# Softmax self-attention in one block, with its first stacks made by the engines

## The chip, the cores and the metric

The kernel runs on one core of a Trainium2 chip. The metric is the device time of one execution in microseconds: the median of three runs for the kernel before. A core has five engines that run side by side and meet at semaphores: PE (TensorE, matrix products and transposes; PEld is its weight load), DVE (VectorE), ACT (ScalarE), POOL (GpSimd) and SP (SyncE, which here issues DMAs). Each engine works through its own list of instructions in order.

## The reference

A four-layer decoder on x of 2 x 512 x 128, all in 4-byte floats. Every layer normalises x, adds a self-attention, then a cross-attention to 32 context rows, then a feed-forward part. Self-attention has 16 heads of 8 channels. Three of the four are softmax attentions: layer 0 (silu on q, k and v, a scale by head, causal), layer 2 (plain, not causal) and layer 3 (rotary angles on q and k, causal). Layer 1 has squared scores and no softmax. In short:

```python
q, k, v = [split_heads(norm(x) @ W) for W in (Wq, Wk, Wv)]   # 16 heads of 8
scores = einsum('bhqd,bhkd->bhqk', q, k) * scale              # causal in layers 0, 1, 3
out = einsum('bhqk,bhkd->bhqd', softmax(scores), v)
x = x + merge(out) @ Wo
```

## The kernel before

One instruction block follows another, with a barrier of all engines between them. A softmax layer has three: self_attention_project (norm, transposes, the projection, and on DVE the work on q and k: sums of squares and scaling in layer 0, rotation in layer 3, nothing in layer 2), softmax_heads, and self_attention_out.

Tokens lie in 8 tiles of 128, four to a batch. Four heads make a group: groups 0 to 3 are batch 0, groups 4 to 7 batch 1. Two groups make a pair p of 0 to 3; qk holds a pair's q and k side by side, 128 columns a tile. So that two-byte products give four-byte accuracy, each q and k is split into three two-byte parts (high, mid, low) and six part products are stacked along the contraction axis: 6 x 8 rows, then columns for the shift, 64 in all (PARTS, SHIFT, STACK). Stacked and transposed they lie in kT and qT, three slots for pairs 0 to 3.

How kT and qT are filled: for each pair PE transposes q and k (turn, L1054) into banks 2 to 5, ACT casts the high part (L1261), DVE subtracts (L1274), ACT casts the mid part (L1263), DVE subtracts the low part (L1277). SP stores the parts to DRAM, each to its repeated places (store_part, L983), waits for all six stores of the pair, and reads the stacks back with four loads (lay_out, L990). scores() for the first step of a group waits for its pair's loads (laid_out). Rows 48 to 63 of each half of kT hold ones and of qT zeros, filled in the setup block (L2849 on DVE, L2841 on POOL).

The scores are computed twice. First, a step at a time, for the maxima: scores (L1081, with the mask products L1085 in causal layers) into a ring of three PSUM banks, reduced by DVE (maxima, L1187); 12 steps a group in causal layers, 16 in layer 2. POOL turns a group's maxima into three parts (make_shift, L1017 to L1021) and writes them beside the query stack that it makes itself out of qk (stack_queries, L1002 to L1008). PE transposes that stack (shifted_T, L1065), ACT copies it (copy_shifted, L1164) to q2T, and PE computes the scores a second time, transposed and shifted (scores_T, L1100). ACT takes exponentials out of banks 2 to 5 (weights, L1158), POOL masks them in causal layers (L1034), PE multiplies with the values (values, L1118), and the output is copied by ACT (L1168), transposed by PE (output_T, L1128) into the ring and divided by DVE (finish, L1197 and L1199).

Order: PE does all scores of group 0 and AHEAD (8 or 10) of group 1, then the transposes for q2T of group 0 and the first scores_T. Then tensor_group runs for g in 0 to 7 in steps u of 1 to 8: in steps 1 to 3 the remaining score steps of group g + 1, from step 4 on the first AHEAD of group g + 2, at step 6 the transposes for q2T of group g + 1. ACT, DVE and POOL follow the same steps. A ring bank is filled again when the item three places before has been read (wait_emptied), in the order that ring_order writes out.

## Time and profile before

| | us |
|---|---|
| median of 3 runs | 1112.74 (1111.33 to 1113.52) |
| profiled execution, device time | 1105.84 |
| its span | 1104.1 |
| PE busy | 747.5 (68%) |
| DVE busy | 613.5 (56%) |
| ACT busy | 477.9 (43%) |
| POOL busy | 337.7 (31%) |

The span is cut into stages that follow each other: each layer's self-attention, cross-attention and feed-forward part, separated by barriers. The share of busy time over the whole span therefore says little of one stage. A stage is read from its own rows: when an engine starts, how long it sat idle before, and what ended that idle time (the name behind the arrow).

### The profile page before, as it was taken

Reading aid. Unit: us, or ns where it says so; the run is one execution under the profiler, and the core shown is the slowest. Engines: PE = TensorE matmul, PEld = TensorE weight load, DVE = VectorE, ACT = ScalarE, POOL = GpSimd, SP = SyncE. Lnnn points to the kernel's source line nnn. Section 1 sums busy time; section 2 is a strip of 40 time slices with the busy share of each in tenths; the row PEclk is TensorE's granted clock in tenths of the full one; section 3 lists DMA queues with packets and bytes.
Section 4 is the critical chain, followed back from the end, with each engine's and each line's share of the span. In section 5 each row is a group of like instructions: output and inputs, shape, how many; then the busy total and the mean of one; then the engine's idle time right before and its main releaser. Section 6 shows DMA issues by size and latency. Waiting matters only on the chain. (4 is left out here: it accounts for less than half of the span.)

```text
span 1104.1 us, 15088 instructions
## 1 busy us (share of the span) xinstructions
PE 747.5 (68%) x5170; PEld 442.3 (40%) x5170; DVE 613.5 (56%) x1514; ACT 477.9 (43%) x718; POOL 337.7 (31%) x658
## 2 busy tenths in 40 slices
PE   3179846699317778899983888863447986726660
PEld 1145423545103336667772122241224543526660
DVE  6667556520785544411123788557856755656673
ACT  2237713231029964332213277832233772308661
POOL 4327635200113202100004122120043762347563
PEclk9559987799658999799996599995566998958885
DMA  8240000000000000101102400000015000226732
GB/s 305 56 145 30 2 1 1 1 1 0 0 1 1 1 1 1 40 29 39 38 9 75 126 30 1 1 1 1 1 48 153 30 2 1 71 70 167 171 115 76
DMA packets 33484, 50.74 MB, mean 46 GB/s; under 512 B 4164, under 2 KB 22596, under 8 KB 33064
## 3 DMA queue, kind: packets, MB, share of 16 engines
q1 hardware_dynamic: 31432, 45.81, 13.2%
q0 software_dynamic: 1984, 4.07, 2.0%
q8 instruction: 38, 0.62, 0.2%
q14 instruction: 30, 0.25, 0.1%
HBM read 37.34 MB, written 12.52 MB: 45 GB/s over the span
## 5 line engine op out<-in xcount | busy, mean ns | idle before, releaser
L1187 DVE TENSOR_REDUCE l_attn_maxes<-psum 128x1 f32<-128x512 f32 (+2 forms) x320 | 183.3, 630 | 67.2 <-PE psum L1085 45.4
L1158 ACT ACTIVATE l_attn_probs<-psum 128x1024 f32<-128x1024 f32 (+1 forms) x192 | 147.5, 814 | 44.8 <-PE psum L1100 44.6
L1081 PE MATMUL psum<-heads_kT,heads_qT 64*128 64x512 bf16 (+3 forms) x384 | 108.1, 370 | 48.0 <-DMA heads_kT<-l_attn_stacks 39.1
L138 POOL TENSOR_TENSOR rstd<-var_eps,minus_half 128x4 f32<-128x4 f32 x24 | 24.7, 1027 | 271.8 <-DVE var_eps L124 271.8
L1118 PE MATMUL psum<-l_attn_probs,l_attn_v_now 128*32 128x512 f32 (+3 forms) x768 | 84.7, 513 | 9.8 <-POOL l_attn_probs L1034 8.3
L146 PE MATMUL psum<-constants,x_normed 128*128 128x128 f32 x96 | 30.1, 449 | 85.7 <-DVE x_normed L129 85.6
L1100 PE MATMUL psum<-l_attn_q2T,heads_kT 64*128 64x512 bf16 (+3 forms) x384 | 67.4, 347 | 10.3 <-ACT l_attn_probs L1158 5.7
L1984 DVE SCALAR_TENSOR_TENSOR l_ffn_acc<-psum,l_ffn_gates,l_ffn_acc 128x128 f32<-128x128 f32 x64 | 18.0, 344 | 92.7 <-PE psum L1967 92.7
L156 ACT COPY x_normed_T<-psum 128x512 f32<-128x512 f32 x24 | 14.1, 586 | 126.1 <-PE psum L146 126.1
L1034 POOL TENSOR_SCALAR_AFFINE_SELECT l_attn_probs<-l_attn_probs 128x256 f32<-128x256 f32 x128 | 51.0, 409 | 47.4 <-ACT l_attn_probs L1158 46.4
L1081 PEld LDWEIGHTS psum<-heads_kT,heads_qT 64*128 64x128 bf16 x384 | 32.2, 99 | 78.3 <-DMA heads_kT<-l_attn_stacks 39.9
L1976 ACT ACTIVATE l_ffn_hT<-psum 128x1024 f32<-128x1024 f32 x32 | 32.8, 1024 | 67.7 <-PE psum L1954 67.7
L1967 PEld LDWEIGHTS psum<-l_ffn_w,l_ffn_hT 128*128 128x128 f32 x512 | 58.3, 192 | 3.3 <-issue 3.3
L1954 PE MATMUL psum<-x_normed_T,l_ffn_w 128*128 128x512 f32 x128 | 59.0, 617 | 0.9 <-DVE l_ffn_probs L2037 0.9
L1967 PE MATMUL psum<-l_ffn_w,l_ffn_hT 128*128 128x128 f32 x512 | 58.3, 275 | 0.0
L146 PEld LDWEIGHTS psum<-constants,x_normed 128*128 128x128 f32 x96 | 16.9, 176 | 97.6 <-DVE x_normed L129 91.9
L1164 ACT COPY l_attn_q2T<-psum 128x1024 bf16<-128x1024 bf16 x24 | 24.3, 1011 | 66.9 <-PE psum L1065 66.9
L1100 PEld LDWEIGHTS psum<-l_attn_q2T,heads_kT 64*128 64x128 bf16 x384 | 19.9, 94 | 80.3 <-ACT l_attn_probs L1158 42.3
L1085 PEld LDWEIGHTS psum<-ident_halves_bf,mask_halves_bf 64*128 64x128 bf16 x512 | 42.4, 105 | 18.6 <-issue 7.2
L1085 PE MATMUL psum<-ident_halves_bf,mask_halves_bf 64*128 64x64 bf16 x512 | 49.6, 205 | 0.0
L734 DVE TENSOR_TENSOR l_attn_probs<-l_attn_probs,constants 128x256 f32<-128x256 f32 x64 | 28.8, 456 | 34.0 <-ACT l_attn_probs L663 32.8
L663 ACT ACTIVATE l_attn_probs<-psum 128x1024 f32<-128x1024 f32 (+3 forms) x64 | 42.5, 704 | 4.1 <-PE psum L590 3.1
(340 smaller groups left out, 1630.5 us busy)
## 6 DMA issues: line engine op xcount, KB each, us to landing
l_ffn_w_up<-in_l_up SPq DMA_DIRECT2D x31, 256.0 KB
l_attn_stacks<-l_attn_split SPq DMA_DIRECT2D x24, 192.0 KB, 3.4
heads_qT<-l_attn_stacks SPq DMA_DIRECT2D x24, 192.0 KB
heads_kT<-l_attn_stacks SPq DMA_DIRECT2D x24, 192.0 KB
l_ffn_w<-in_l_w SPq DMA_DIRECT2D x16, 256.0 KB, 2.7
l_ffn_w_down<-in_l_down SPq DMA_DIRECT2D x31, 129.0 KB, 4.1
l_attn_stacks<-l_attn_split SPq DMA_DIRECT2D x24, 128.0 KB, 3.6
constants<-in_consts SPq DMA_DIRECT2D x1, 1782.0 KB, 7.8
```

What stands on the lines that cost most here:

```text
L146: last = pe.transpose(core.bank[t // TPB][:, (t % TPB) * P:(t % TPB + 1) * P], core.xn[:, t, :], core.ident)
L663: act.activation(probs[kt % 2][:, 2 * pair:2 * pair + 2, q_from:SEQ], src, ACT.Exp if softmax else ACT.Square, scale=cfg.scale).then_inc(e ...
L1034: pool.affine_select(at, at, [[0, 2], [1, P]], ALU.is_ge, 0.0, base=0, channel_multiplier=-1)\
L1081: last = pe.matmul(out, heads_of(qT, g, h // 2, half)[:, qt * P:(qt + 1) * P], heads_of(kT, g, h // 2, half)[:, 0:width], start=True, stop ...
L1085: last = pe.matmul(out[:, at:at + STACK], core.mask_halves[rows_of(half), part, :], core.ident_halves[rows_of(half), :], start=False, stop ...
L1100: last = pe.matmul(core.bank[2 + 2 * (u % 2) + half][:, 0:SEQ - q_from], heads_of(kT, g, pair, half)[:, kt * P:(kt + 1) * P], q2T[g % 2][r ...
L1118: last = pe.matmul(core.bank[6][32 * h:32 * h + 32, q_from:SEQ], v_now[g % 2][:, kt, h, :], probs[(g * TPB + kt) % 3][:, h, q_from:SEQ], s ...
L1158: act.activation(probs[(g * TPB + kt) % 3][:, 2 * pair:2 * pair + 2, q_from:SEQ], core.psum[:, b0:b0 + 2, 0:SEQ - q_from], ACT.Exp, scale= ...
L1187: dve.tensor_reduce(maxes[g % 2][:, qt, heads[0]:heads[-1] + 1:2], ring_bank(item)[:, 0:len(heads) * width].rearrange("p (h w) -> p h w", ...
L1954: last = pe.matmul(core.bank[2 + 2 * (c % 2) + b], w1[p][:, c * P:(c + 1) * P], core.xnT[:, b * SEQ:(b + 1) * SEQ], start=True, stop=True)
L1967: last = pe.matmul(core.bank[6 + b][:, t * P:(t + 1) * P], hT[p][:, c, at:at + P], w2[p][:, c * D:(c + 1) * D], start=c == 0, stop=c == C - 1)
L1976: act.activation(hT[p][:, c, :].rearrange("p (b s) -> p b s", b=BATCH), core.psum[:, 2 + 2 * (c % 2):4 + 2 * (c % 2), :], ACT.Gelu).then_i ...
```

## The change

For the three softmax layers self_attention_project and softmax_heads become one block, softmax_attention. Layer 1 keeps the old path.

- Setup: the fills of kT and qT leave the setup block. In layer 0 POOL fills slots 1 and 2, as four-byte words, behind its part of the norm.
- DVE finishes q and k of batch 0 only; batch 1 is finished in three pieces behind steps 2, 4 and 6 of group 0. The sums of squares of layer 0 are made for both batches ahead, by a product and a tree of additions on contiguous columns instead of a reduction over strided ones.
- Pair 0's kT and qT don't go through DRAM. POOL makes the query stack (as before, for its later use too), DVE makes the parts of a key stack and ACT their repeats. PE transposes both for group 0 into banks 6 and 7, and ACT copies them to kT and qT. Group 1's are transposed into the ring behind the scores of group 0, and DVE copies them.
- Pair 1 is turned and split ahead of the scores; pairs 2 and 3 are turned in group 1, steps 1 and 4, through a ring bank. The three go through DRAM as before.
- Only 3 scores of group 1 precede the first q2T transposes; the others of the first AHEAD follow the first scores_T.
- ACT loads the table of the exponentials ahead of the first q2T copy. POOL's stack makes two repeats of the high part with one instruction.
- Some semaphores share a name.

```diff
-    STACKED, LAYOUTS = 4, 4
-    FILLS = 6
+    BEFORE_Q2, TURN_AT = 3, {1: 2, 4: 3}
+    STACKED, LAYOUTS = 3, 4
+    FILLS = 7
...
+            order = [("scores", 0, i) for i in range(S)] + [("k", 1, 0), ("q", 1, 0)]
+            order += [("scores", 1, i) for i in range(BEFORE_Q2)] + [("q2", 0, 0)]
+            order += [("scores", 1, i) for i in range(BEFORE_Q2, AHEAD)]
...
+                    if g == 1 and u in TURN_AT:
+                        order.append(("turn", TURN_AT[u], 0))
...
+        def sum_squares(dve, link, b):
...
+            link(dve.tensor_tensor(scratch[:, :], flat[:, of(b)], flat[:, of(b)], ALU.mult))
+            for half in (DH // 2, DH // 4):
+                link(dve.tensor_tensor(squares[:, :, 0:half, :], squares[:, :, 0:half, :],
+                                       squares[:, :, half:2 * half, :], ALU.add))
+            link(dve.tensor_tensor(total, squares[:, :, 0, :], squares[:, :, 1, :], ALU.add))
...
+        def stack_keys(dve, link, half):
+
+            src, to, left = channels(0, 1, half), stack_of(key_stack, half), key_rest[half][:, :, :, :]
+            first, second, third = [to[:, :, at, :].rearrange("p (t a) d -> p t a d", t=TPB) for at in (0, 3, 5)]
+            dve.tensor_copy(first, src).then_inc(key_part.handle, 1)
+            dve.wait_ge(key_part.handle, key_part.at(2 * half + 1))
+            link(dve.tensor_tensor(left, src, first, ALU.subtract))
+            dve.tensor_copy(second, left).then_inc(key_part.handle, 1)
+            dve.wait_ge(key_part.handle, key_part.at(2 * half + 2))
+            dve.tensor_tensor(third, left, second, ALU.subtract).then_inc(stack_k.handle, 1)
+
+        def repeat_keys(act, half):
+
+            to = stack_of(key_stack, half)
+            act.wait_ge(key_part.handle, key_part.at(2 * half + 1))
+            act.copy(to[:, :, 1:3, :], spread(to[:, :, 0, :], 2, 2)).then_inc(stack_k.handle, 1)
+            act.wait_ge(key_part.handle, key_part.at(2 * half + 2))
+            act.copy(to[:, :, 4, :], to[:, :, 3, :]).then_inc(stack_k.handle, 1)
...
+            engine.tensor_copy(places(high), thrice(high)).then_inc(done.handle, 1)
...
+        def first_T(pe):
+
+            pe.wait_ge(filled.handle, filled.at(5))
+            pe.wait_ge(stack_k.handle, stack_k.at(2 * STACKED))
+            transpose_stacks(pe, two_bytes(core.bank[6]), key_stack, 0, first_ps)
+            pe.wait_ge(stack_q.handle, stack_q.at(2 * STACKED))
+            transpose_stacks(pe, two_bytes(core.bank[7]), stack[0], 0, first_ps)
+
+        def second_T(pe):
+
+            for item, a in ((("k", 1, 0), key_stack), (("q", 1, 0), stack[0])):
+                wait_emptied(pe, item)
+                transpose_stacks(pe, two_bytes(ring_bank(item)), a, 1, ring_full)
...
+                if g == 0:
+                    pe.wait_ge(first_copied.handle, first_copied.at(2))
+                elif g == 1:
+                    pe.wait_ge(second_copied.handle, second_copied.at(2))
+                else:
+                    pe.wait_ge(laid_out[g // 2 % 3].handle, laid_out[g // 2 % 3].at(LAYOUTS * 16))
...
+                if g == 1 and u in TURN_AT:
+                    turn(pe, TURN_AT[u])
...
+                if g == 1 and u in TURN_AT:
+                    take_high(act, TURN_AT[u])
+                if g == 1 and u - 1 in TURN_AT:
+                    take_mid(act, TURN_AT[u - 1])
...
+        def copy_second(dve):
+            for item, to in ((("k", 1, 0), kT), (("q", 1, 0), qT)):
+                wait_filled(dve, item)
+                dve.tensor_copy(to[:, 0, 1, :, :], two_bytes(ring_bank(item))).then_inc(second_copied.handle, 1)
...
+                if g == 0 and u in (2, 4, 6):
+                    finish_heads(dve, link, 1, u // 2 - 1)
+                if g == 1 and u in TURN_AT:
+                    take_rest(dve, TURN_AT[u])
+                if g == 1 and u - 2 in TURN_AT:
+                    take_low(dve, TURN_AT[u - 2])
...
+                norm_tensor(core, pe)
+                project(pe)
+                turn(pe, 1)
+                first_T(pe)
                 for i in range(S):
                     scores(pe, 0, i)
-                for i in range(AHEAD):
+                second_T(pe)
+                for i in range(BEFORE_Q2):
                     scores(pe, 1, i)
                 shifted_T(pe, 0)
                 scores_T(pe, 0, 0)
+                for i in range(BEFORE_Q2, AHEAD):
+                    scores(pe, 1, i)
...
+                norm_scalar(core, act)
+                evacuate(act)
+                for half in range(2):
+                    repeat_keys(act, half)
+                take_high(act, 1)
+                copy_first(act)
+                take_mid(act, 1)
+                act.preload_act_table_set("exp_and_others")
...
+                for n in range(3):
+                    finish_heads(dve, link, 0, n)
+                wait_ready(dve, 0)
+                for half in range(2):
+                    stack_keys(dve, link, half)
+                take_rest(dve, 1)
                 for i in range(S):
                     maxima(dve, 0, i)
+                    if i == 2:
+                        take_low(dve, 1)
+                copy_second(dve)
...
-                    link(pool.memset(core.qT[at, :, :, :, :], 0.0))
...
-                    dve.memset(core.kT[at, :, :, :, :], 1.0).then_inc(made, 1)
```

## Rows read from the trace of the kernel before

**Rows 1.** timeline (start us, us, engine, line; [idle before]), PE's first scores
```profile
58.55 0.10 PEld L1081 LDWEIGHTS psum<-heads_kT,heads_qT 64*128 64x128 bf16 x1 [13.35 <-DMA heads_kT<-l_attn_stacks]
...
608.04 0.13 PEld L1081 LDWEIGHTS psum<-heads_kT,heads_qT 64*128 64x128 bf16 x3 [13.92 <-DMA heads_kT<-l_attn_stacks]
...
831.61 0.10 PEld L1081 LDWEIGHTS psum<-heads_kT,heads_qT 64*128 64x128 bf16 x1 [12.65 <-DMA heads_kT<-l_attn_stacks]
```

**Rows 2.** windows: us, PE PEld DVE ACT POOL busy, clock, DMA, GB/s
```profile
58.55:70.00 11.45, 10.80 (x92) 6.85 (x92) 10.08 (x20) 0.20 (x1) 1.27 (x5) 0.50 0.48 143
855.00:864.00 9.00, 8.13 (x108) 4.57 (x108) 7.19 (x15) 6.79 (x12) 7.02 (x23) 1.00 0.05 12
97.00:98.00 1.00, 1.00 (x19) 0.83 (x16) 0.60 (x1) 0.43 (x2) 0.72 (x3) 1.00 0.07 29
```

**Rows 3.** timeline, ACT in L0: first exponentials
```profile
72.12 3.35 ACT L1158 ACTIVATE l_attn_probs<-psum 128x1024 f32<-128x1024 f32 x4
...
77.39 1.24 ACT L1158 ACTIVATE l_attn_probs<-psum 128x512 f32<-128x512 f32 x2 [1.92 <-PE psum L1100]
```

**Rows 4.** source line L1164, L0 and L2: ns min/median/max, starts
```profile
L1164 ACT COPY l_attn_q2T<-psum x8: 1012/1013/1014, 69.8 to 132.5; 128x1024 bf16<-128x1024 bf16 x8
...
L1164 ACT COPY l_attn_q2T<-psum x8: 1006/1006/1012, 624.3 to 708.1; 128x1024 bf16<-128x1024 bf16 x8
```

**Rows 5.** timeline, setup block and first norm
```profile
1.30 0.57 SPq L2832 DMA_DIRECT2D constants<-in_consts  x1
...
8.65 5.18 DVE L2849 MEMSET heads_kT<- 32x6144 bf16 x1 [1.34 <-issue]
...
15.19 0.87 DVE L119 BATCH_NORM_STATS2 bn_stats<-x_resid 128x6 f32<-128x128 f32 x4 [0.53 <-PEq L2828]
```

**Rows 6.** page, DMA issues: KB each, us to landing
```profile
constants<-in_consts SPq DMA_DIRECT2D x1, 1782.0 KB, 7.8
```

**Rows 7.** timeline, POOL in L2: first cast, what follows both halves
```profile
594.24 0.39 POOL L1002 CAST l_attn_stack<-l_attn_qk 128x128 bf16<-128x128 f32 x1
...
600.56 0.29 POOL L1026 COPY l_attn_v_now<-l_attn_v 128x128 f32<-128x128 f32 x1
```

**Rows 8.** source line L1005: ns min/median/max
```profile
L1005 POOL TENSOR_TENSOR l_attn_rest<-l_attn_qk,l_attn_stack x24: 468/488/918, 44.8 to 888.8; 128x128 f32<-128x128 f32 x24
```

**Rows 9.** timeline, PE in L0: eight transposes
```profile
68.74 1.02 PE L1065 MATMUL psum<-ident_bf,l_attn_stack 128*128 128x128 bf16 x8
```

**Rows 10.** timeline, DVE in the projections of L0 and L3
```profile
25.30 2.07 DVE L242 TENSOR_TENSOR l_attn_scratch<-l_attn_qk 128x1024 f32<-128x1024 f32 x1 [5.22 <-ACT l_attn_v L335]
...
37.58 0.23 DVE L294 TENSOR_SCALAR l_attn_norm<-l_attn_norm 128x128 f32<-128x128 f32 x1
...
39.48 1.97 DVE L307 TENSOR_TENSOR l_attn_qk<-l_attn_qk,l_attn_factor 128x1024 f32<-128x1024 f32 x1
...
807.62 1.29 DVE L284 TENSOR_TENSOR l_attn_scratch<-l_attn_qk,constants 128x512 f32<-128x512 f32 x2 [4.56 <-ACT l_attn_v L335]
...
808.95 1.22 DVE L286 TENSOR_TENSOR l_attn_qk<-l_attn_qk,constants 128x1024 f32<-128x1024 f32 x1
```

**Rows 11.** timeline, ACT in L2: batch 0's last evacuation
```profile
588.96 0.27 ACT L335 ACTIVATE l_attn_v<-psum 128x128 f32<-128x128 f32 x1
```

**Rows 12.** lines by form, DVE: busy us, mean ns, idle before
```profile
L2529 DVE COPY l_ffn_block_x<-psum 128x512 f32<-128x512 f32 x6 | 4.1, 682 | 1.0 <-PE psum L2431 1.0
```

**Rows 13.** timeline, DVE in L0, group 1
```profile
84.19 3.22 DVE L1187 TENSOR_REDUCE l_attn_maxes<-psum 128x1 f32<-128x512 f32 x6 [0.53 <-PE psum L1085]
```

**Rows 14.** timeline, PE in L0: first score of group 4
```profile
94.46 0.22 PE L1081 MATMUL psum<-heads_kT,heads_qT 64*128 64x128 bf16 x1
```

**Rows 15.** timeline, SP in L0
```profile
43.70 3.95 SPq L983 DMA_DIRECT2D l_attn_stacks<-l_attn_split  x6
...
49.12 1.65 SPq L990 DMA_DIRECT2D heads_qT<-l_attn_stacks  x2
...
89.35 1.55 SPq L990 DMA_DIRECT2D heads_qT<-l_attn_stacks  x2
```

333 lines of the change are left out of this document (229 added, 104 removed).

## The prediction

> **What bounds the kernel now.** The change touches the three softmax self-attention layers (L0, L2 and L3 by the layer's number) and the setup block. I read first what ends PE's longest waits. In all three layers the first score matmul comes after 12.65 to 13.92 us of an empty weight-load queue, and a DMA into heads_kT ends each of these waits, 39.9 us together [rows 1]. So a round trip through DRAM bounds the start of each layer: split on the engines, store, lay out again. Next I read the pace behind it. Once the groups run, one stretch of 9 us has PE busy 8.13, DVE 7.19, ACT 6.79 and POOL 7.02 at a granted clock of 1.00: no engine is free, and they wait for each other in turn through three ring banks. Between the first score and the first exponentials PE is busy 10.80 of 11.45 us at a granted 0.50, the 1.2 GHz level [rows 2]. So a step taken out ahead of the first score is a gain in full, and a step put into the groups costs nearly its length. The change does both. The last view is ACT in L0: after the first score at 58.55 come the q2T copy at 69.8, the first exponential at 72.12 and the fifth step's at 77.39 [rows 3, 4], that is 11.3, 13.6 and 18.8 us later.
>
> **Setup.** Removed: the fills of kT (the second ends on DVE at 13.83) and of qT on POOL. The next block's norm starts at 15.19, 1.36 later. Without them DVE waits for the constants, issued at 1.30 and landed 7.8 later [rows 5, 6], so at 9.1, or 9.7 counted from the end of the issue. With the same 1.36 of casts and barrier the norm starts at 10.5 to 11.0: gain 4.4. The fills of slots 1 and 2 move to POOL in L0, behind the norm; the columns are two thirds as many, and POOL has nothing else to do until batch 0 is ready. I price them at nothing; their cover is the DVE work priced next.
>
> **Up to the first score.** New: batch 0 alone is finished, POOL makes the first query stack from it, PE transposes, ACT copies, scores start. POOL's two halves took from 594.24 to 600.56, 6.3 us, in L2 [rows 7]. The new form has one repeat of two places for two repeats, so the same columns. One of its subtractions takes 468 to 918 ns, median 488 [rows 8]: the long ones stand beside DVE's work on SBUF. There is such work in the new form too, so I keep 6.3; without any of it some 1.0 less. Behind POOL come 8 transposes, 1.02 at the low clock [rows 9], and a copy of 1024 columns on ACT, 1.01 [rows 4]; with 0.1 of handing over that is 8.4 us from "batch 0 ready" to the first score. The key stack lies beside POOL's 6.3: six DVE operations of about 0.3 (a quarter of the 1.22 of 1024 columns [rows 10]) with ACT's four repeats between them, under 3 us, then k's transposes and copy, 2 more. It costs nothing while POOL takes over 5.
>
> The Trainium skill ("SBUF — State Buffer", section "Who interferes with whom") says that a DVE instruction with two SBUF inputs, or in a two-port mode, and a GpSimd instruction that reads SBUF shut each other out for a whole instruction. The subtraction's row agrees in kind (918 against 488). By the rule taken at its worst POOL would wait for all of DVE's key parts, and each layer would start about 1 us later, 3 us in all.
>
> When batch 0 is ready: L0's sums start at 25.30 on DVE. Now they are two strided passes of 1024 columns a batch, about 2.0 each; then a contiguous product and a tree of 512, 256 and 128. A contiguous 1024-column operation takes 1.22 in L3 [rows 10], so I take 3.0 a batch, 6.0 for both: 31.3. The small operations of a batch take 1.9 (37.58 to 39.48) and the scaling 1.22 where it took 1.97: ready at 34.4, where now both batches end at 41.45 [rows 10]. First score 42.8 instead of 58.55: gain 15.7 (13.5 if these operations stay as slow as now). L2: batch 0's last evacuation ends at 589.23 [rows 11], first score 597.65 instead of 608.04: 10.4. L3: rotation starts at 807.62 and takes 1.29 + 1.22 + 1.22, ready at 811.5 [rows 10], first score 819.9 instead of 831.61: 11.7. Sum of starts with the setup: 4.4 + 15.7 + 10.4 + 11.7 = 42.2 us. A block's barrier goes in each layer too; it is inside these gaps.
>
> **Group 0.** Behind the first 12 scores (16 in L2) PE now makes 16 transposes and DVE two copies of 1024 two-byte columns out of PSUM. No row shows such a copy: 512 four-byte columns out of PSUM take 0.68 [rows 12], 1024 in SBUF 1.22 [rows 10]. I take 1.1 each, nearest to the same column count. With take_low (0.7, as for 512 columns) DVE has 2.9 us more here, and 1 us of waiting for k's transposes and for the next score. Only 3 scores of group 1 now precede the q2 transposes, and the table load in the 1.3 us between the q2T copy and the first exponential is made earlier; so that exponential comes 14.6 after the first score in L0 (13.6 now), but 5 more scores (7 in L2) stand ahead of the second one in PE's queue. Step by step at the low clock: second exponential at 17.8, fifth step's near 22.8 against 18.8, so 4.0 us late in L0 and L3 (3 to 5). In L2 the same count gives 3.3, since its DVE had more idle time here.
>
> The Trainium skill ("VectorE: DVE Perf Modes", section "Why PSUM operands drop a tier") caps a two-byte copy out of PSUM at two elements a cycle. By it each copy would take an estimated 0.66, and the three layers together would be 2.6 us faster. No row of this trace shows it.
>
> The finishing of batch 1 goes into group 0 on DVE, behind steps 2, 4 and 6: three pieces, 3.1 us in L0, 3.7 in L3 [rows 10]. DVE has gaps in group 0, since PE is slow there; I take 1.2 of it, bounds 0 and 3.7.
>
> **Group 1.** Steps 1 and 4 get a turn each: four transposes (under 1.0, [rows 9]), an ACT copy and a cast of 512 columns (half of 1.01 and a little, 0.6 each), two DVE subtractions (0.7 each), and one of three ring banks. In step 1 ACT takes the turned bank only after the output copy, which waits for PE's last values; DVE waits in order for ACT, the maxima behind it wait for DVE, and the scores of step 3 on PE for these. I count 2.0 us by the end of step 3. Then pair 2's layout: DVE's last maximum of step 3 of group 1 ends near 86.15 (the third of six from 84.19 [rows 13]); pair 2's first score is at 94.46 [rows 14]; 8.3 us lie between. Needed: take_low 0.7; two stores at 0.66 (3.95 for 6) and 1.5 from the last issue's end to the layout's start; and 8 from a layout's issue at 89.35 to the last traffic in 97:98 [rows 2, 15]. That is 11.5, so PE stands 3.2 us at step 4 of group 2, less what other delays have paid of it by then; turn 3's 1.5 to 2 are paid inside it. So 2.0 + 3.2, say 5.3, for L0 and L3 each (2 if delays are caught up and the data is in time, 9 if all adds up). L2's groups are longer, 12.0 us against 9.0 [rows 4], so its layout lands in time; its turns cost 4.5 (2.5 to 7). Pair 1's layout is asked for 5.5 us after the first score, lands by 14 and is wanted past 17: nothing. Pair 3's has three groups: nothing. On SP, pair 0's six stores and four loads vanish and those of pairs 2 and 3 move behind group 1; nothing else is queued there.
>
> **Sum.** Gains 42.2. Costs: L0 and L3 4.0 + 1.2 + 5.3 = 10.5 each, L2 3.3 + 4.5 = 7.8, together 28.8. Net 13.4 us. The profiled execution took 1105.84 (span 1104.1), so 1092.4 for it; the median of the runs is 1112.74, 6.9 more, so 1099.3 for the median.
>
> **Rivals.** (a) The delays are caught up. DVE's 7.19 and ACT's 6.79 of 9 us [rows 2] leave some 2 us a group for five more groups, and if PE's queue doesn't hold the others up, only about half of the 28.8 stays: net 28, 1085. For it: idle gaps in each group. Against: PE at 8.13 of 9, in order. (b) Slower: PE's clock. In L0 the granted clock is 0.50 through the whole score phase although PE is 94% busy [rows 2]. If the new gaps in groups 0 and 1 hold it there for one more group in each layer, that group's 8.1 us of PE take 16: at least 7.4 more a layer, 22 in all, 1121. It decides from 4.5 us more a layer. Against: the fifth step's exponential now comes 5.3 us after the first, so the slow stretch is short. (c) The change doesn't bring the first score forward as far: if POOL's stack with its hand-overs is as long as today's round trip (13 us instead of 8.4), 14 us of gain go, and it is 1113.
>
> **Chances.** My forecast 0.58, (a) 0.22, (b) 0.12, (c) 0.08. About 0.2%, 2.2 us, is what a measurement of this kernel can tell from no change. My case and (a) are faster; of (c), which straddles no change, 0.05 is the same, 0.02 faster and 0.01 slower: faster 0.82, same 0.05, slower 0.13. With all costs at their low ends the time is 1082, at their high ends about 1117; the range reaches to (a) and (c) and leaves out (b): 1083 to 1113.
>
> **What would show it.** The first score at about 38 us in L0 (setup included), and no DMA ahead of PE's first score in any layer. A gap of PE at step 4 of group 2 in L0 and L3, ended by a DMA into heads_kT, and none in L2. A granted clock of 1.00 by the end of group 0. Five scores between the first and the second step of group 0. The forecast is wrong if POOL's first stack takes over 9 us, if that DMA gap is missing, or if the groups behind it don't run at the 9.0 and 12.0 us of now.

## The result and the profile after

The changed kernel takes 1091.87 us (median of 4 runs, 1091.27 to 1092.54) where the kernel before takes 1112.03 (4 runs, 1109.89 to 1113.52). The ratio is 0.9820, with a 95% interval of 0.9802 to 0.9838: 20.2 us less. The forecast was 1099.3 in a range of 1083 to 1113. The profiled execution took 1091.82 (span 1090.1), 14.0 less than that of before; the prediction's sum was 13.4.

The gain comes from the starts and is partly given back in the groups. In the table "start" runs from a layer's first BATCH_NORM_STATS2 to its first score, "groups" from there to the end of the last addition to the residual, "setup" up to layer 0's first BATCH_NORM_STATS2. All are read from the times in the traces. The second traces are those of two later runs of the same kernels, told of below.

| us | setup | L0 start | L0 groups | L2 start | L2 groups | L3 start | L3 groups | everything else |
|---|---|---|---|---|---|---|---|---|
| before | 15.2 | 43.4 | 90.4 | 28.1 | 118.0 | 33.4 | 88.6 | 687.0 |
| before, second trace | 15.2 | 42.8 | 90.4 | 28.3 | 119.0 | 33.6 | 88.5 | 691.0 |
| after | 10.7 | 30.4 | 98.2 | 18.5 | 125.4 | 20.8 | 98.0 | 688.1 |
| after, second trace | 10.7 | 29.2 | 96.8 | 16.5 | 123.7 | 22.2 | 99.4 | 685.6 |

So the three starts give 35 to 37 us, the setup 4.5, and the groups take 22 to 25 back.

**The starts.** PE's first scores in the trace of after, L0, L2 and L3 (start us, us, engine, line, tiles; in brackets the idle time before and what ended it). They answer [rows 1]:

```profile
41.07 0.10 PEld L1239 LDWEIGHTS psum<-heads_kT,heads_qT 64*128 64x128 bf16 x1 [1.37 <-ACT heads_qT L1354]
...
588.80 0.13 PEld L1239 LDWEIGHTS psum<-heads_kT,heads_qT 64*128 64x128 bf16 x3 [1.37 <-ACT heads_qT L1354]
...
809.37 0.10 PEld L1239 LDWEIGHTS psum<-heads_kT,heads_qT 64*128 64x128 bf16 x1 [1.37 <-ACT heads_qT L1354]
```

Where a DMA ended 12.65 to 13.92 us of idle time, ACT's copy of the query stack now ends 1.37. Ahead of it in L0 lie POOL's query stack and the start of the norm, read from the timelines of DVE and POOL of after; they answer [rows 5] and [rows 7]:

```profile
9.32 0.29 DVE L3101 CAST mask_halves_bf<-constants 128x256 bf16<-128x256 f32 x1 [9.32 <-DMA constants<-in_consts]
...
10.66 0.87 DVE L120 BATCH_NORM_STATS2 bn_stats<-x_resid 128x6 f32<-128x128 f32 x4 [0.54 <-PEq L3085]
...
13.18 5.10 DVE L130 TENSOR_SCALAR x_normed<-x_resid,mean_var,rstd 128x128 f32<-128x128 f32 x8
24.77 1.23 DVE L1027 TENSOR_TENSOR l_attn_scratch<-l_attn_qk 128x1024 f32<-128x1024 f32 x1 [6.49 <-ACT l_attn_v L1331]
```

```profile
14.44 1.80 POOL L1451 MEMSET heads_qT<- 32x2048 f32 x1
16.30 1.83 POOL L1451 MEMSET heads_kT<- 32x2048 f32 x1
18.19 1.84 POOL L1451 MEMSET heads_qT<- 32x2048 f32 x1
20.08 1.80 POOL L1451 MEMSET heads_kT<- 32x2048 f32 x1
...
33.78 0.52 POOL L1090 CAST l_attn_stack<-l_attn_qk 128x128 bf16<-128x128 f32 x1 [9.44 <-DVE l_attn_qk L1048]
...
38.82 0.29 POOL L1148 COPY l_attn_v_now<-l_attn_v 128x128 f32<-128x128 f32 x1
```

The wait for the constants ends at 9.32, where 9.1 to 9.7 was forecast, and the norm starts 4.5 us earlier. But the eight operations that write x_normed take 5.10 us. In the same layer of before they took 2.36, in its timeline of DVE:

```profile
17.71 2.36 DVE L129 TENSOR_SCALAR x_normed<-x_resid,mean_var,rstd 128x128 f32<-128x128 f32 x8
```

The only thing beside them that is new is POOL's four fills, which the prediction had priced at nothing.

**The groups.** Windows of after in L0: between the first score and the first q2T copy, then groups 0, 1, 2 and 3, each from its q2T copy to the next (us, busy time of PE, PEld, DVE, ACT and POOL with the number of instructions, granted clock, DMA share, GB/s). The first and the last line answer [rows 2]:

```profile
41.07:52.36 11.29, 9.87 (x90) 6.82 (x90) 9.52 (x18) 1.75 (x2) 1.67 (x6) 0.50 0.31 82
52.36:64.07 11.71, 10.02 (x95) 4.97 (x96) 8.44 (x17) 6.02 (x9) 4.31 (x14) 0.60 0.06 24
64.07:76.69 12.62, 10.24 (x119) 5.68 (x118) 9.96 (x19) 9.04 (x14) 7.94 (x21) 1.00 0.26 67
76.69:89.70 13.01, 9.73 (x111) 5.12 (x110) 7.69 (x16) 6.82 (x10) 7.38 (x21) 0.87 0.45 130
89.70:98.40 8.70, 8.28 (x111) 4.43 (x110) 7.12 (x15) 6.60 (x10) 6.44 (x21) 1.00 0.20 77
```

Groups 0, 1 and 2 took 10.5, 8.8 and 8.8 us before, by the same distances. Groups 1 and 2 hold most of the loss. What PE waits for there, in the timelines of PE and SP of after, L0; the first line answers [rows 14], the SP lines [rows 15]:

```profile
84.74 0.23 PE L1239 MATMUL psum<-heads_kT,heads_qT 64*128 64x128 bf16 x1 [2.33 <-DMA heads_kT<-l_attn_stacks]
85.74 1.09 PE L1286 MATMUL psum<-constants,l_attn_oT 128*128 128x128 f32 x4 [0.16 <-DVE l_attn_maxes L1402]
```

```profile
69.34 4.30 SPq L996 DMA_DIRECT2D l_attn_stacks<-l_attn_split  x6
75.11 1.55 SPq L1003 DMA_DIRECT2D heads_qT<-l_attn_stacks  x2
76.70 1.43 SPq L1003 DMA_DIRECT2D heads_kT<-l_attn_stacks  x2
```

Pair 2's layout is asked for at 75.11 and its first score runs at 84.74, 9.6 us later; 2.33 us of that PE stands. Right behind it four transposes take 1.09 us that take 0.63 elsewhere: the granted clock has fallen. In L3 of the same trace there is next to no wait for the layout (0.03 us), but one for DVE's subtraction a group earlier, and the clock falls behind that one. PE's timeline of after in L3:

```profile
839.47 0.39 PE L1239 MATMUL psum<-heads_kT,heads_qT 64*128 64x512 bf16 x1 [1.28 <-DVE l_attn_remains L1383]
```

The window behind it (columns as above; clock 0.63, with DMA busy at 0.66):

```profile
839.40:844.00 4.60, 4.53 (x37) 2.24 (x37) 2.83 (x6) 2.38 (x4) 3.00 (x9) 0.63 0.66 171
```

Group 1 of L3 takes 14.6 us there and group 2 9.2, so that the layout is in time.

### The profile page after: what moved, and what is told of

The parts are those of the page before. It is cut to its first block and busy times, and to the rows that moved or that the text cites. A ratio compares the mean times of both kernels' runs of the same rounds, so it can differ in the third digit from the quotient of the medians.

```text
span 1090.1 us, 15255 instructions
## 1 busy us (share of the span) xinstructions
PE 761.9 (70%) x5245; PEld 448.8 (41%) x5254; DVE 609.5 (56%) x1540; ACT 484.6 (44%) x730; POOL 333.0 (31%) x639
## 5 line engine op out<-in xcount | busy, mean ns | idle before, releaser
L1239 PE MATMUL psum<-heads_kT,heads_qT 64*128 64x512 bf16 (+3 forms) x384 | 108.3, 375 | 22.5 <-DVE l_attn_maxes L1402 10.5
L139 POOL TENSOR_TENSOR rstd<-var_eps,minus_half 128x4 f32<-128x4 f32 x24 | 24.6, 1025 | 277.8 <-DVE var_eps L125 277.8
L1276 PE MATMUL psum<-l_attn_probs,l_attn_v_now 128*32 128x512 f32 (+3 forms) x768 | 87.7, 530 | 8.0 <-POOL l_attn_probs L1156 6.5
L147 PE MATMUL psum<-constants,x_normed 128*128 128x128 f32 x96 | 30.4, 453 | 84.9 <-DVE x_normed L130 84.7
L1258 PE MATMUL psum<-l_attn_q2T,heads_kT 64*128 64x512 bf16 (+3 forms) x384 | 70.7, 351 | 8.5 <-ACT l_attn_q2T L1358 4.2
L157 ACT COPY x_normed_T<-psum 128x512 f32<-128x512 f32 x24 | 14.1, 585 | 130.0 <-PE psum L147 130.0
L2665 PE MATMUL psum<-l_ffn_xT,l_ffn_w_up 128*128 128x128 f32 x248 | 37.5, 316 | 7.5 <-DMA l_ffn_w_up<-in_l_up 6.2
```

Of the source, the lines that this page charges most:

```text
L147: last = pe.transpose(core.bank[t // TPB][:, (t % TPB) * P:(t % TPB + 1) * P], core.xn[:, t, :], core.ident)
L1239: last = pe.matmul(out, heads_of(qT, g, h // 2, half)[:, qt * P:(qt + 1) * P], heads_of(kT, g, h // 2, half)[:, 0:width], start=True, stop ...
L1258: last = pe.matmul(core.bank[2 + 2 * (u % 2) + half][:, 0:SEQ - q_from], heads_of(kT, g, pair, half)[:, kt * P:(kt + 1) * P], q2T[g % 2][r ...
L1276: last = pe.matmul(core.bank[6][32 * h:32 * h + 32, q_from:SEQ], v_now[g % 2][:, kt, h, :], probs[(g * TPB + kt) % 3][:, h, q_from:SEQ], s ...
L2665: last = pe.matmul(products(bank)[:, chunk(i, c)], w_up[:, up_at(s) + i, at:at + P], xT[s % 2][:, i * P:(i + 1) * P], start=True, stop=True)
```

## The experiments

The theory after the traces: the engine-built stacks carry the gain; of the price, one part is POOL's fills beside x_normed, another is pair 2, which reaches PE late in L0 and L3 unless PE is held up a group earlier. The rivals are with each run. "Ratio" is to the kernel before on the same chip. Runs of one kernel scatter by some 0.5% around their median here, so differences of less than some 4 us between two variants are read from stages of the traces and not from the medians.

**The two kernels again.** The changed kernel unaltered:

> The changed kernel once more, unaltered, beside the two that follow and on the same chip. Theory: what differs between two executions of one program here is where TensorE's granted clock falls: the projection of L2 took 7.42 us in the changed kernel's trace and 6.02 in two variants that don't touch it, and the wait for the layout in L3 was there in some and not in others. So the stages that the change doesn't touch differ by 1 to 3 us between its two traces, the sum of groups 1 and 2 in L0 and L3 is nearly the same (25.6 and 23.8 us before; 24 to 26 now) whichever of the two waits shows, and the median lies between 1088 and 1092. Rival: the two traces agree within 0.5 us in every stage; then the differences of 1 to 3 us seen between variants in untouched stages belong to their edits.

Measured: 1087.63 us (1083.93 to 1089.69), ratio 0.9776 (0.9755 to 0.9797), a little better than in the first comparison and 0.4 us under the range that was expected. The second trace (1085.79) differs from the first by 6 us, as the table shows: L2's projection takes 6.0 us for 7.4, the clock doesn't fall in L2's group 1 (15.4 us for 17.5), and now L3 waits for the layout too. PE's timeline of the second trace, L0 and L3:

```profile
82.40 0.23 PE L1239 MATMUL psum<-heads_kT,heads_qT 64*128 64x128 bf16 x1 [1.61 <-DMA heads_kT<-l_attn_stacks]
...
846.95 0.23 PE L1239 MATMUL psum<-heads_kT,heads_qT 64*128 64x128 bf16 x1 [2.85 <-DMA heads_kT<-l_attn_stacks]
```

Groups 1 and 2 together: L0 25.6 and 23.7 us in the two traces, L3 23.8 and 26.4, where they took 17.7 before. The theory holds for the stages: where the clock falls is not the same in every execution, and it moves 1 to 3 us from stage to stage. Whether that is the execution or the chip isn't shown, since it isn't on record on which chip the first trace was taken.

The kernel before, unaltered:

> The kernel before once more, unaltered, for a second trace of it. Its traced execution took 1105.84 us, while its other runs lie between 1103.9 and 1114.8 with medians of 1110.7 to 1112.5; against that one trace the changed kernel's two traces are 14.0 and 20.1 us shorter, against the medians 20 to 25. Theory: the first trace of before was a fast one by where the granted clock fell, in stages that the change doesn't touch or ahead of the first scores; a second one takes about 1111, its norm-to-first-score stretches and its stages outside the three layers together are some 5 us longer than in the first, and its groups run at the same 8.8 and 12.3 us. Rival: the second trace takes within 1.5 us of 1105.84, so that runs without a trace are longer by themselves, or the difference lies inside the groups of the three layers, where the change was priced.

Measured: 1112.97 us (10 runs), ratio 1.0001 (0.9985 to 1.0018); the traced execution took 1110.49. Of the 4.7 us between its span and that of the first trace 4.0 lie in "everything else", 1.1 in L2's groups (one group of 12.3 instead of 11.3), and L0 is 0.6 shorter. The part of the theory on the starts was wrong: they differ by 0.6 at most. So the first trace of before was a quick one in stages that the change doesn't touch.

**The fills.** POOL waits for x_normed before it fills:

```diff
                 if not core.tails_filled:
+                    pool.wait_ge(core.sig("ln_xn").handle, core.sig("ln_xn").at(TILES))
                     for half in range(2):
```

> Edit: in L0 POOL's four fills of slots 1 and 2 wait until DVE has written all of x_normed. Theory: these fills, priced at nothing in the prediction, are what stretches DVE's eight x_normed operations in L0 from 2.36 us (before) to 5.10 us; with the fills behind them the eight take 2.4 us again, PE's projection starts about 2.7 us earlier, the first score of L0 comes at about 38.4 instead of 41.07, and the whole is 2.7 us shorter than the changed kernel: about 1089.1 against its 1091.9 median. The fills then end near 23 and the small memsets near 26, so DVE's first product over batch 0 (now 24.77, then about 22) may be held by up to 0.9 us, which makes the low end of the gain 1.8. Rival: x_normed is slow for another reason (x or the statistics come late, the setup's casts), then the eight stay at about 5 us and the time at 1091.9; or the fills, moved on, hold up DVE's sums by as much as they held up x_normed, then the first score stays within 0.5 us of 41.07.

Measured: ratio 0.9792 (0.976 to 0.9825). DVE's timeline in L0, and POOL's fourth fill:

```profile
13.25 2.36 DVE L130 TENSOR_SCALAR x_normed<-x_resid,mean_var,rstd 128x128 f32<-128x128 f32 x8
21.39 1.23 DVE L1027 TENSOR_TENSOR l_attn_scratch<-l_attn_qk 128x1024 f32<-128x1024 f32 x1 [5.79 <-ACT l_attn_v L1331]
```

```profile
21.30 1.80 POOL L1452 MEMSET heads_kT<- 32x2048 f32 x1
```

x_normed is back at 2.36, L0's start is 26.95 us instead of 30.4 and 29.2: 2.3 to 3.5 less, as expected. DVE's product over batch 0 runs wholly beside a fill and takes the same 1.23 as without one. The whole can't be told from the changed kernel.

The fills back in the setup block, all three slots:

```diff
+                for half in range(2):   # DVE, ahead of the wait for the constants; POOL likewise with qT and 0.0
+                    dve.memset(core.kT[at, :, :, :, :], 1.0).then_inc(made, 1)
                 dve.wait_ge(loaded, 32)
```

> Edit: undoes the setup part: kT's and qT's tails are filled in the setup block again, all three slots, on DVE and POOL, and POOL fills nothing in L0. Theory: the norm of L0 starts 4.5 us later (15.2 instead of 10.7) but x_normed takes 2.4 us instead of 5.1 and the projection isn't held up, so the first score of L0 is only 1.0 to 1.6 us later (42.1 to 42.7 instead of 41.1) and the whole 1 to 1.6 us slower than the changed kernel in the same job: of the 4.4 us that the prediction gave to the setup about 3 were lost again in the same block. Rival: the fills cost little where they stand now, then the first score comes 4 us or more later (45) and the whole is 4 us slower.

Measured: 1090.97 us, ratio 0.9808 (0.9791 to 0.9825), 3.3 us above the changed kernel on the same chip. The first score of L0 comes at 42.75, 1.7 and 2.9 us later than in the two traces of after, x_normed takes 2.54. So the removal from the setup is worth 1.7 to 2.9 us and not 4.4: between the theory's 1.0 to 1.6 and the rival's 4. The 3.3 us of the medians are nearer to the rival, but such a difference isn't told from medians here.

**The first stacks.** Pair 0 through DRAM again (the core of the edit; the second transposes and copies go too, POOL fills all three slots, and the counters of the signals follow):

```diff
-                first_T(pe)
+                turn(pe, 0)          # then turn(pe, 1), as before
...
-                    repeat_keys(act, half)
+                take_high(act, 0)
...
-                for p in range(1, GROUPS // 2):
+                for p in range(GROUPS // 2):
```

> Edit: undoes the part of the change that builds the first stacks on the engines: pair 0 is turned, split, stored and laid out through DRAM like the other pairs, ahead of pair 1; everything else of the new block stays (batch 0 finished first, tree of sums, fills in L0, turns in group 1, no key stack, no second copies in group 0). It prices the two halves of the gain ahead of the first score apart. Theory: from batch 0 ready to the first score it took 17.1 us by DRAM in the kernel before and 7.4 us in the changed one, so each first score comes 9 to 10 us later (L0 about 50.5 instead of 41.1), while group 0 loses 16 transposes and two DVE copies, worth about 1 to 2 us: the whole 22 to 27 us slower than the changed kernel, 1114 to 1119, that is no faster than before: the earlier finishing of batch 0 alone is eaten by the new work in groups 0 to 2. Rival: without the stacks the groups run as before, and the earlier finishing of batch 0 (7.7 us in L0, 2 to 4 in the others) and the setup stay as a gain: 1100 to 1105.

Measured: 1117.77 us, ratio 1.0060 (1.0036 to 1.0085): slower than before, as the theory had it. The traced execution is the slowest of the ten, at 1123.75. PE's timeline in L0 up to the first score:

```profile
35.39 1.97 PE L1192 MATMUL psum<-constants,l_attn_qk 128*128 128x128 f32 x8 [6.99 <-DVE l_attn_qk L1048]
52.13 0.26 PE L1236 MATMUL psum<-heads_kT,heads_qT 64*128 64x128 bf16 x1 [14.77 <-DMA heads_kT<-l_attn_stacks]
```

From batch 0 ready to the first score it is 16.7 us, with the stacks 7.3 in both traces of after. The three starts sum to 100.4 us, with the stacks to 69.7 and 67.9. (1.7 us of L0's are the larger fills: x_normed takes 6.81.) The groups sum to 319.8, as in after (321.6 and 319.8): the first exponential comes 1.0 us earlier without the transposes and copies of group 0, as the theory had added, but nothing of it is left at the end of the groups (L3's group 1 takes 16.7 us with the clock at 0.50 for 10 of them). So all of the gain is the stacks', and the rest of the change by itself doesn't pay for what it costs in the groups.

The repeats by DVE instead of ACT:

```diff
+            dve.tensor_copy(to[:, :, 1:3, :], spread(to[:, :, 0, :], 2, 2)).then_inc(stack_k.handle, 1)
...
+            dve.tensor_copy(to[:, :, 4, :], to[:, :, 3, :]).then_inc(stack_k.handle, 1)
...
-                    repeat_keys(act, half)
```

> Edit: undoes the part of the change in which ACT makes the repeats in the first key stacks; DVE makes them itself, between its casts (four more DVE operations of about 0.3 us, two of 256 and two of 128 two-byte columns). Theory: the key stack lies beside POOL's query stack, which takes 5.1 us in L0 (33.78 to 38.88) and ends last; the key stack, 2.9 us now, becomes about 4.1, and the key transposes and copy (2.0 us more) still end before the query's. So the first scores come as now (28.4 us after batch 0's evacuation in no layer later by more than 0.3), and the whole stays within 2 us of 1091.9: the repeats by ACT are worth nothing measurable. Rival: the longer work of DVE on SBUF holds up POOL's stack by an operation or two, or pushes the key copy on ACT into the query copy's way; then the first score is 0.7 to 1.5 us later in each layer and the whole 2 to 4.5 us slower.

Measured: 1087.94 us, ratio 0.9808 (0.9754 to 0.9863). In L0 PE waits 2.85 us instead of 1.89 for the key stack, and the first score comes 7.45 us behind batch 0 where it came 7.3. PE's timeline in L0:

```profile
32.31 1.12 PE L1194 MATMUL psum<-constants,l_attn_qk 128*128 128x128 f32 x4 [7.11 <-DVE l_attn_qk L1048]
36.27 1.01 PE L1201 MATMUL psum<-ident_bf,l_attn_key_stack 128*128 128x128 bf16 x8 [2.85 <-DVE l_attn_key_stack L1124]
39.76 0.29 PE L1241 MATMUL psum<-heads_kT,heads_qT 64*128 64x128 bf16 x1 [1.10 <-ACT heads_qT L1356]
```

The theory holds: PE still waits for POOL's stack behind the key stack, and the repeats by ACT are worth 0.1 to 0.3 us a layer.

**Group 0.** The old order in PE's queue:

```diff
-    BEFORE_Q2, TURN_AT = 3, {1: 2, 4: 3}
+    BEFORE_Q2, TURN_AT = AHEAD, {1: 2, 4: 3}
```

> Edit: the query transposes of group 0 and its first transposed scores stand behind all 8 (10 in L2) scores of group 1 in PE's queue, as in the kernel before, instead of behind 3. It prices the term 'group 0 lag' of the prediction (4.0 us late in L0 and L3, 3.3 in L2 at the fifth step's exponential; the trace shows 1.4, 2.2 and 1.8 us). Theory: the new order itself costs nothing, the lag is the 16 transposes and two copies on DVE that are new in group 0; then with the old order the first exponential comes about 5 us later (PE first makes 5 more scores at the low clock and DVE's maxima pace them), the second follows within 1 us, the fifth step's exponential comes 1 to 2 us later than in the changed kernel, and the whole is 3 to 6 us slower: 1095 to 1098. Rival: the five (seven) scores between the first and the second step are the lag, as the prediction said; then the fifth step's exponential comes no later than in the changed kernel, and the time is 1091.9 or up to 4 us less.

Measured: 1092.34 us, ratio 0.9841 (0.9818 to 0.9863). The first exponential comes 2.5 us later in L0 and L3 (4.0 and 4.2 in L2, against the two traces), the second 0.5 (0.9 or 1.1 in L2), the fifth step's 0.1 to 1.2, where the rival had it no later; the groups of the three layers sum to 324.2 us against 321.6 and 319.8. So the rival falls by the stages. The median alone wouldn't tell: it lies by the rival's 1091.9, though the ratio is above both of the changed kernel (0.9820 and 0.9776). By the groups the new order is worth 2.6 to 4.4 us, less sure than it looks, since two traces of one kernel differ by 1.8 there; at the fifth step's exponential it is worth less than the theory said.

ACT in L0, the fifth step's exponential in after, with the old order, and with the first pair by DRAM:

```profile
61.34 1.17 ACT L1318 ACTIVATE l_attn_probs<-psum 128x512 f32<-128x512 f32 x2 [1.91 <-PE psum L1258]
60.72 1.08 ACT L1318 ACTIVATE l_attn_probs<-psum 128x512 f32<-128x512 f32 x2 [1.49 <-PE psum L1258]
70.90 1.08 ACT L1315 ACTIVATE l_attn_probs<-psum 128x512 f32<-128x512 f32 x2 [1.47 <-PE psum L1255]
```

Behind the first score of each (41.07, 40.34 and 52.09) these are 20.3, 20.4 and 18.8 us. Before it was 18.8 [rows 3]. So in L0 what makes the fifth step late is not the order but what is new in group 0 with the stacks, the 16 transposes and DVE's two copies.

**Pair 2 and its layout.** The high part ahead of the output copy:

```diff
                 weights(act, g, u)
+                if g == 1 and u in TURN_AT:
+                    take_high(act, TURN_AT[u])
                 if u == 1 and g > 0:
                     copy_output(act, g - 1)
-                if g == 1 and u in TURN_AT:
-                    take_high(act, TURN_AT[u])
```

> Edit: in steps 1 and 4 of group 1 ACT casts the turned bank's high part ahead of the output copy instead of behind it. Theory: in step 1 DVE waits 1.4 us in order for that cast, the cast waits for the output copy, and the output copy for PE's last values of group 0; PE then stands 1.2 to 1.3 us at a score (ended by DVE's subtraction) in each of the three layers, and in L2 and L3 the granted clock falls to 0.50 within 2 us after that. With the cast first the subtraction starts about 1.1 us earlier, PE's wait at the score shrinks from 1.3 to below 0.4, and each layer's group 1 is 1.0 us shorter (3 in all). If the short wait is also what lets the clock fall, group 1 stays at 1.00 in L2 and L3 and another 2 us each come back: 1091.9 - 3 - 4 = about 1085. Rival: the delay is only passed on (PE waits for something else next, in L0 for the layout by DMA at step 4 of group 2, where the gap of 2.3 us grows by what was won), then L0 gains nothing and the whole stays within 2 us of 1091.9 with the clock falling as now.

Measured: 1086.59 us, ratio 0.9784 (0.9753 to 0.9815). PE's timeline in L0, at the wait for the subtraction and at the wait for the layout:

```profile
67.97 0.39 PE L1239 MATMUL psum<-heads_kT,heads_qT 64*128 64x512 bf16 x1 [0.29 <-DVE l_attn_remains L1383]
...
82.17 0.23 PE L1239 MATMUL psum<-heads_kT,heads_qT 64*128 64x128 bf16 x1 [1.97 <-DMA heads_kT<-l_attn_stacks]
```

Against the second trace of after, group 1 is 1.1 us shorter in L0 and in L3, but group 2 is 1.8 and 0.3 longer and the wait for the layout grows from 1.61 to 1.97 and from 2.85 to 3.16 us. Only L2, which has no such wait, keeps its 1.3 us (15.4 to 14.1). So the theory holds for the wait at the score, and the rival for the gain in L0; in L3 0.8 of the 1.1 us are left, less than what the two traces of after differ by.

Pair 3 turned a group later:

```diff
-    BEFORE_Q2, TURN_AT = 3, {1: 2, 4: 3}
+    BEFORE_Q2, TURN_AT = 3, {(1, 1): 2, (2, 4): 3}   # by group and step
```

> Edit: pair 3 is turned and split in step 4 of group 2 instead of step 4 of group 1; everything else stays. Theory: the layout of pair 2 in L0 (issued at 75.11, landed at 84.7, 9.6 us, where PE stands 2.33 us and the clock falls for 3.3 us after it) is slow because pair 3's six stores, issued from 78.17 on, move beside it; with them a group later the layout lands 1 to 2 us earlier and the gap at step 4 of group 2 shrinks to 1 us or less, while turn 3's own cost of about 1 us moves from group 1 to group 2: L0 gains 1 to 3 us (1 from the gap, up to 1.7 where the clock then stays up), L2 and L3 nothing (there no such gap is to be seen). In all 1089 to 1091 against 1091.9. Rival: the layout takes its 9 us whatever else moves (the same kind of layout took 8.3 us in the kernel before with nothing beside it); then group 1 gets shorter by turn 3's cost, the data is wanted that much earlier, the gap grows to 3.3 us and may appear in L3 too: 1092 to 1094.

Measured: 1096.72 us, ratio 0.9873 (0.9847 to 0.99): slower than the changed kernel. PE's timeline in L0:

```profile
82.94 0.23 PE L1239 MATMUL psum<-heads_kT,heads_qT 64*128 64x128 bf16 x1 [2.78 <-DMA heads_kT<-l_attn_stacks]
```

Pair 2's layout, alone now, is issued at 74.42 and its first score runs at 82.94, 8.5 us (8.9 and 9.6 in after): 0.4 to 1.1 less, where the theory had 1 to 2. PE's waits for it are 2.78 us in L0 and 3.08 in L3, and behind each the clock is at 0.50 for 6.8 us, so that group 2 takes 15.1 and 15.5 us. The theory falls, the rival holds: most of the layout's time stays, and a shorter group 1 makes PE wait for it longer.

Pair 2 turned in group 0:

```diff
-                if g == 0 and u in (2, 4, 6):
-                    finish_heads(dve, link, 1, u // 2 - 1)
+                if g == 0 and u in (1, 2, 3):
+                    finish_heads(dve, link, 1, u - 1)
...
+    TURN_AT = {(0, 5): 2, (1, 4): 3}   # by group and step
```

> Edit: batch 1 is finished behind steps 1, 2 and 3 of group 0 (instead of 2, 4 and 6), pair 2 is turned and split in step 5 of group 0 (instead of step 1 of group 1); pair 3's turn stays in step 4 of group 1. Theory: in L0 and L3 pair 2's way through DRAM is what sets the end of group 2: whatever was won in group 1 in the earlier variants came back as a longer wait for the DMA into heads_kT (1.4 to 3.2 us). Turned some 6 us earlier, the layout lands 6 us earlier, the wait at step 4 of group 2 is gone in L0 and L3, and the clock doesn't fall behind it (3.3 us at 0.50 now). Group 2 takes 9.0 us instead of 13.0 in L0 and of 12.9 to 15.5 in the variants' L3; the turn's cost of 1.3 us moves to group 0. Pair 2's stores also no longer lie beside group 1, whose 1.3 us wait for DVE's subtraction goes too. In all 6 to 9 us less: 1083 to 1086. Rival: group 0 is DVE's and PE's at 1.2 GHz; the earlier finishing, the turn and its two subtractions lengthen group 0 by 3 to 4 us in each of the three layers and hold the clock low for as long; then the gain is eaten and the whole lies within 2 us of 1091.9, or above in L2, which has no such wait to lose.

Measured: 1085.10 us, ratio 0.9768 (0.9722 to 0.9814). The first score of pair 2 waits for nothing, in PE's timeline in L0:

```profile
81.98 0.22 PE L1239 MATMUL psum<-heads_kT,heads_qT 64*128 64x128 bf16 x1
```

The wait for the layout is gone in L0 and L3, group 2 takes 9.0 us and group 1 10.3. Group 0 grows by 3.2 to 3.9 us in L0 and L3 and by 0.9 to 1.5 in L2. In sum the groups take 315.4 us, 4.4 to 6.2 less. Both held: the gap goes as the theory had it, and the rival's price of 3 to 4 us in group 0 is paid in L0 and L3.

**Together.** The three edits in one kernel (fills behind x_normed, high part first, pair 2 in group 0):

> Edit: the three edits together that the traces point to: POOL's fills behind x_normed in L0, the cast of the high part ahead of the output copy, and batch 1 finished in steps 1 to 3 with pair 2 turned in step 5 of group 0. Theory: they pay in different places (ahead of the first score of L0: 3.4 us; the wait for the subtraction in groups 0 and 1: about 1 us a layer; the wait for the layout and the clock behind it in L0 and L3: 3 to 4 us each), so they add up: 1091.9 - 3.4 - 2 - 7 = about 1079.5, range 1076 to 1084. Rival: one delay hides behind the other and the best is that of a single edit, 1085 to 1087.

Measured: 1079.97 us (1078.95 to 1083.02), ratio 0.9736 (0.969 to 0.9782). Starts 64.4 us, groups 314.1: the gains of the later fills and of pair 2 in group 0 add up (the high part's share, 1.3 us of the groups, is no more than traces of one kernel differ by). All four runs lie below every run of the changed kernel (1083.93 to 1092.54). With the sums of squares split as well:

```diff
-                    for b in range(BATCH):
-                        sum_squares(dve, link, b)
+                    sum_squares(dve, link, 0)
+                    sum_squares(dve, link, 1, (0,))   # the product alone; the rest behind batch 0's scaling
```

> Edit: the three edits of before together, and in L0 DVE finishes batch 0 right behind the product of batch 1's sum of squares; the rest of that sum (two halvings, the total, the maximum, 1.7 us) follows behind batch 0's scaling, so the key stack starts as before while POOL can begin the query stack. Theory: batch 0's square root is there 1.6 us before DVE comes to it (28.95 against 30.59 in the changed kernel); batch 0 is ready 1.6 us earlier, POOL's stack, which ends last, starts that much earlier, and the first score of L0 comes 1.2 to 1.6 us earlier than with the three edits (24.0 to 24.5 us behind the norm's start, 25.65 there). In all 1.0 to 1.6 us less than the 1080.0 median of the three edits. Rival: DVE's key stack, unmoved, and ACT's square root of batch 1 in front of its repeats now end last, or DVE's work beside POOL's lengthens POOL's stack; then the first score moves by less than 0.5 us and the time stays at 1080.

Measured: 1079.62 us (1073.58 to 1080.65), ratio 0.9696 (0.967 to 0.9721), but L0's start is 25.71 us, as without the split (25.65). DVE's timeline in its L0, and PE's:

```profile
24.29 0.99 DVE L1043 TENSOR_SCALAR l_attn_norm<-l_attn_norm 128x128 f32<-128x128 f32 x1
```

```profile
33.28 1.01 PE L1202 MATMUL psum<-ident_bf,l_attn_key_stack 128*128 128x128 bf16 x8 [3.92 <-DVE l_attn_key_stack L1125]
34.08 1.06 PE L1202 MATMUL psum<-ident_bf,l_attn_stack 128*128 128x128 bf16 x8
```

Batch 0 is ready at 28.2 instead of 29.0, not 1.6 earlier: a TENSOR_SCALAR that takes 0.22 elsewhere takes 0.99 beside POOL's last memsets. And the key stack now ends last: the query stack's transposes wait for nothing. The rival holds; the lower ratio isn't the split's.

## Why the prediction came out right, and where it didn't

**The starts** were forecast at 15.7, 10.4 and 11.7 us; the two traces of after show 13.0 and 14.2, 9.6 and 11.6, 12.6 and 11.2 against the first of before. The step behind them, a round trip of 17 us replaced by a path of 8.4, held (7.3). In L0 of the first trace batch 0 is ready 23.0 us behind the norm's start instead of 19.2: 2.7 from x_normed, and 1.1 because the projection took 8.0 us for 6.9, with the clock at 0.50 longer (in the second trace it took 6.7). POOL's stack gave 1.2 back: 5.1 us instead of 6.3, since the row of L2 it was taken from had three long operations in it, of 0.92, 0.86 and 0.77 us, each beside one of DVE's subtractions in SBUF; in after none takes over 0.52. DVE's work was priced well: product and tree 2.9 a batch (3.0 forecast), scaling 1.23 (1.22).

**The setup** gave its 4.5 (4.4 forecast), but the step "I price them at nothing", of the fills, failed. Its cover was DVE's later work; what DVE does at the moment they start had no term. They cost 2.3 to 3.5 us (the run with later fills), more than half of the setup's gain.

**The groups** were forecast to cost 10.5, 7.8 and 10.5 us. They cost 7.8 and 6.4, 7.5 and 5.7, 9.4 and 10.8. Within them two terms were off, in opposite directions. The lag of group 0 at the fifth step's exponential was 0.9 to 2.2 us instead of 3.3 to 4.0, and up to the second q2T copy, with the finishing of batch 1, group 0 cost 0.6 to 1.3 us in L0, 2.2 to 2.6 in L2 and 2.5 to 2.6 in L3, where 5.2, 3.3 and 5.2 were forecast. The first exponential already came 1.6 us earlier than forecast (13.0 behind the first score, not 14.6), half of it by the two copies, in DVE's timeline of after in L0:

```profile
48.50 0.69 DVE L1394 COPY heads_kT<-psum 128x1024 bf16<-128x1024 bf16 x1
49.35 0.69 DVE L1394 COPY heads_qT<-psum 128x1024 bf16<-128x1024 bf16 x1 [0.16 <-PE psum L1199]
```

They took 0.69 us, not 1.1. The Trainium skill's cap ("VectorE: DVE Perf Modes", section "Why PSUM operands drop a tier") gave an estimated 0.66, and the trace agrees with it. Five scores do stand between the first and the second step: 2.9 us lie between their exponentials, 0.9 before. But that they cost 3 us at the fifth step was the wrong step: with the old order the fifth step's exponential comes no earlier, and without the transposes and copies it comes as before in L0. The new order buys an earlier first exponential, and L0's lag is the new work in group 0; in L2 and L3 0.5 to 1.1 us of it are left without that work, whose cause stays open.

The other term, turns and layout (5.3, 4.5, 5.3), was too small in L0 and L3: groups 1 and 2 lost 8.0 and 6.0 us in L0, 5.3 and 3.1 in L2, 6.2 and 8.8 in L3. The wait for the layout is there at the step that was named, in L0 of both traces (2.33 and 1.61 us, 3.2 forecast) and in L3 of the second (2.85), and none in L2. In L3 of the first trace the gap, whose absence was to speak against the forecast, is missing: the clock had fallen in group 1 instead. What had no term is a clock that falls for 3 to 7 us behind a wait: the mechanism of rival (b), at another place and smaller. It isn't all of the excess, since L0 of the second trace loses 6.0 us without a fall. It wasn't that group 0 stays slow; the clock is up by the end of group 0 and falls again. The forecast said that "turn 3's 1.5 to 2 are paid inside" the wait for the layout. The run with pair 3 a group later bears that out in part: L0's group 1 is 1.2 to 1.4 us shorter, and the wait 0.5 to 1.2 longer.

**The median** was taken as the sum's time plus 6.9, since before's traced execution lay that far under its median. That step failed: after's traced execution lies at its own median (1091.82 and 1091.87). For the traced execution the sum gave 1092.4. The second trace of before shows why: the first one was quick by 4.0 us in stages outside the change. That is more than half of the 7.4 us between forecast and median.

That the sum's 13.4 us lies so near the 14.0 between the first two traces is in part luck. The gains were 39.7 us where 42.2 were forecast, the costs 24.6 where 28.8 were, and the rest took 1.1 more; the second traces are 24.7 apart.

**The rivals.** (a), delays caught up, isn't seen: from group 3 on the pace in L0 and L3 is 8.7 us instead of 8.8, no more. By its number alone, 1085, it was as near the median as the forecast. (b) is seen in part. (c) isn't: the first scores came as early as forecast to within 3 us.

## What to carry to other kernels

When a start is taken off a DMA round trip, ask which data is the next to need one and how long ahead it is asked for: here the second batch's first pair became the bound, and most of what was gained in the group ahead of it came back as a wait until that pair itself was asked for earlier. Work that is moved onto an idle engine is not free because that engine is idle; look at what the other engines do in the very microseconds where it lands (here DVE's x_normed, 5.10 us for 2.36). Take two traces of each kernel before a difference of half a per cent is put down to a stage.

## What the runs showed of the hardware

POOL's fills shut out one kind of DVE operation and not another. The eight TENSOR_SCALAR into x_normed took 5.10 us with 32x2048 fills beside them and 2.36 without; PE's timeline of after in L0 shows when they come:

```profile
16.38 0.69 PE L147 MATMUL psum<-constants,x_normed 128*128 128x128 f32 x2 [1.56 <-DVE x_normed L130]
18.27 0.69 PE L147 MATMUL psum<-constants,x_normed 128*128 128x128 f32 x2 [1.20 <-DVE x_normed L130]
```

The waits end 0.14 us behind the ends of the first two fills (16.24 and 18.13). A TENSOR_TENSOR with two inputs in SBUF took 1.23 us beside such a fill and as much without. The Trainium skill ("SBUF — State Buffer", section "Who interferes with whom") says both: a DVE instruction in a two-port mode and one of GpSimd block each other for a whole instruction, and two SBUF inputs collide only with an instruction that reads SBUF, which a fill doesn't. That these TENSOR_SCALAR ran in such a mode no row shows. The prediction used the page for the key stack alone, where nothing came of it: POOL's query stack took 5.1 us beside it, not the 6.3 that was forecast.

TensorE's clock fell to 0.50 behind some waits of PE of 1.2 to 3 us and not behind others: behind the 1.28 us in L3 of the first trace of after, not behind the 1.29 and the 1.61 in L0 of the second. Behind a fall in group 1 that group took 17.5 us in L2 instead of 15.4, and 14.6 in L3 instead of 13.0. What decides between the two stays open.

A fall and a wait for the layout stand in for each other. Nine traces have pair 2 turned in group 1: the two of the changed kernel and those of seven variants. In their L0 and L3, eighteen cases, the clock falls in group 1 in six, and PE's wait for the layout in group 2 is then 0.42 us or less; in the other twelve it doesn't fall there, and the wait is 1.38 to 3.16 us.
